# Down stage with one tile's norm per column group; later x requests, gate scalings in two stages, stores per column group

## The chip, the cores and the metric

The kernel runs on all 8 cores of one Trainium2 chip. The cores share no data while it runs; each gets its part of the input and writes its part of the output. The metric is the time of one execution on the device in microseconds (us), which the slowest core sets. A core has five engines that run their own instruction lists in order and meet by semaphores: PE (TensorE, matmuls), DVE (VectorE), ACT (ScalarE), POOL (GpSimd) and SP (SyncE, here only a DMA queue). POOL and ACT can request DMAs too.

## What is computed

One layer: a layernorm, a gated recurrence (a state of 64 x 64 that decays at every token) and a feed-forward block whose weights come as integers. The two results are multiplied and added to the input.

```python
xn = layernorm(x)                              # x: 4 x 4096 x 1024
q, k, v = xn @ Wq, xn @ Wk, xn @ Wv            # 64 columns each
g = sigmoid(xn @ Wg + bg)                      # one gate per token
S = decay * S + (k*g)[:, None] * (v*g)[None, :]   # token after token
s = (q @ S) @ Wo + bo
h = silu(xn @ w_gate.T / 127) * (xn @ w_up.T / 127)   # 3072 columns
f = h @ w_down.T / 127
out = x + s * silu(f)
```

## The kernel before, in words

Each core has 2048 tokens, half of one of the 4 sequences, and works on them as two halves of 1024 tokens (8 row tiles of 128). For the state at its first token, a core with the second half of a sequence also runs keys, values and gates of the 2048 tokens before (the `px` stages; the other cores do the same on zeros), which end in one matmul chain, `S0`.

A half goes through two big stages on PE. The **gate/up stage** makes h for 24 chunks of the 3072 columns, taken in pairs. The first pair of the first half is done in four plain blocks (`plain` 0 to 3, lines 301 to 325): block 0 and 1 take tokens 0 to 511 of chunk 0 and 1, block 2 and 3 take tokens 512 to 1023. All other pairs go through `win`, a scheme of seven block products in place of eight, four positions (quarters) to a pair. It needs sums of the weights (`S1` to `S4`, lines 523 to 543, DVE) and of the tokens (`TS_0`, `TS_1`, lines 716 to 741). Weight tile `gu` number n holds gate and up weights of chunk n; POOL requests it (lines 874 to 879) and five buffers take turns. The **down stage** multiplies h by w_down: for each of the 8 row tiles i two column groups of 512 columns, `down_0` and `down_1`, of 24 matmuls each (L390). Each group is evicted with a silu by ACT (`final_0`, `final_1`, L868), multiplied by DVE with the recurrence's result from PSUM banks 4 and 5 (L787) and added to the residual tile `xr` (L790), which SP loads with `res_load` and stores with `final_1`. Ahead of `down_1`, PE writes the recurrence's result of this row tile into banks 4 and 5 (two matmuls at L410); for that the products L787 of the row tile before must be done.

The x tiles of 128 tokens become columns of the normalized, transposed `xnT` in steps: `x_load` (SP, four buffers `xs`), `stats` (DVE: bn_stats L558 and L559, then L562, L564; POOL: a power L900), `norm` (DVE: a small product `nb`, L569; ACT: the scaled copy `xnt`, L806), `tr` (PE transposes, L424; DVE or, for every fourth tile, ACT copies them), `kvg` (PE: keys, values, gates, queries, L441). Tiles 0 to 7 go through them at the start of the program, tiles 8 to 15 during the first down stage.

The order is a list of (stage, number) that `stage_order()` writes out by hand. Every engine walks the same list and emits its own part of each stage, so a place in the list is a place in the queue of each engine that has a part in it. In the first down stage, `between[i]` holds what lies between the two column groups of row tile i, `behind[i]` what follows them. Before, `behind[0]` to `behind[3]` hold stats, norm, stats, norm of two tiles, and `final_1` of row tile i stands behind `down_0` of row tile i + 1. In `slots`, the list of a gate/up stage, position p holds what follows quarter p of `win`. `gates_1` makes the gates of 8 row tiles and, in the same stage, multiplies all their values and keys with them (L625, L627). Side matmuls (`tr`, `kvg`, `qkT`, `px`, `S0`, `score`, `recur`) alternate between PSUM banks 6 and 7, and each waits until the one two places before it has been read out.

## Time and profile before

| | |
|---|---|
| time, median of 3 runs | 576.28 us (576.02 to 576.5) |
| profiled execution | 575.9 us |
| its span on the slowest core, core 3 | 574.3 us |
| spans of cores 0 to 7 | 572.2, 569.2, 569.6, 574.3, 566.3, 572.4, 569.3, 572.9 us |
| PE busy on core 3 | 530.6 us, 92% of the span |
| DVE, ACT, POOL busy | 53%, 30%, 16% |
| chain that ended last | PE 81%, DVE 7%, DMA 5%, issue 4%, POOL 2%, ACT 1% |

The page lists core 3, the slowest. Its span runs from the first to the last instruction; the execution is 1.6 us longer. Positions below are microseconds from the span's start: plain blocks from 20 to 49, gate/up of the first half to 209, first down stage to 328, gate/up of the second half to 482, second down stage to 569. "Granted clock" is the share of full speed that PE was given; in each short stretch it is either 1 (2.4 GHz) or 0.5 (1.2 GHz).

### The profile page before, as it was taken

How to read it: one execution, taken by the hardware profiler on the slowest of the kernel's cores; microseconds unless marked ns; L12 is line 12 of the kernel's file. 1: busy time of each engine (PE TensorE's matmuls, PEld its weight loads, DVE VectorE, ACT ScalarE, POOL GpSimd, SP SyncE). 2: the span in 40 equal slices, each digit the busy share in tenths (PEclk: the TensorE clock that was granted, in tenths of full speed). 3: DMA queues.
4: the chain of work that ended last, by engine and by line, in shares of the span. 5: the costliest groups of instructions: out<-in, count | busy, mean ns of one | idle time of the engine just before them, and what ended most of it. 6: DMA issues, size and time to landing. Idle time of an engine off the chain costs nothing.

```text
span 574.3 us, 8446 instructions; the slowest of 8 cores (566.3 to 574.3 us)
## 1 busy us (share of the span) xinstructions
PE 530.6 (92%) x2784; PEld 249.2 (43%) x2784; DVE 304.9 (53%) x622; ACT 173.2 (30%) x274; POOL 93.3 (16%) x157
## 2 busy tenths in 40 slices
PE   0778999999999898977799999999999999999996
PEld 0344544445454443433455444444444444444442
DVE  4385676666667644443546275666666653222222
ACT  2342445555453312013200244333333342110110
POOL 2234332222226110000000021112111100000000
PEclk9989999999999999788899999999999999999999
DMA  5969789999997791441031075444455400112211
GB/s 157 189 111 157 119 133 158 154 156 159 159 172 125 136 227 53 148 146 75 37 111 74 37 163 92 76 73 75 79 86 85 81 1 2 73 75 110 111 73 73
DMA packets 25770, 62.03 MB, mean 108 GB/s; under 512 B 2879, under 2 KB 3007, under 8 KB 25728
## 3 DMA queue, kind: packets, MB, share of 16 engines
q0 software_dynamic: 18672, 36.19, 41.3%
q1 hardware_dynamic: 6912, 25.17, 12.4%
q8 instruction: 23, 0.38, 0.3%
q10 hardware_dynamic: 144, 0.14, 0.2%
q14 instruction: 19, 0.16, 0.1%
HBM read 89.28 MB, written 8.39 MB: 170 GB/s over the span
## 4 chain that ended last, share of the span: by engine, by line
PE 81%; DVE 7%; DMA 5%; issue 4%; POOL 2%; ACT 1%; DVEq 0%; ACTq 0%; POOLq 0%; SPq 0%
PE bank L328 46%; PE bank L390 27%; DMA xs<-xtm 3%; DMA gu<-wgu 2%; PE bank L410 2%; DVE bst L558 1%; DVE bst L559 1%; PE bank L460 1%; PE bank L441 1%; POOL rs L900 1%; DVE sg_all L787 1%; POOL t L913 1%; ACT sg_all L868 1%; PE bank L465 0%; DVE mv L562 0%
## 5 line engine op out<-in xcount | busy, mean ns | idle before, releaser
L390 PE MATMUL bank<-wd,hT 128*128 128x512 bf16 x768 | 177.0, 390 | 0.0
L328 PE MATMUL bank<-xs,S_w 128*128 128x512 f16 x552 | 140.7, 381 | 0.0
L390 PEld LDWEIGHTS bank<-wd,hT 128*128 128x128 bf16 x768 | 76.6, 100 | 95.0 <-issue 10.5
L328 PE MATMUL bank<-xnT,gu 128*128 128x512 f16 x368 | 94.6, 379 | 2.5 <-DVE hT L713 2.4
L328 PEld LDWEIGHTS bank<-xs,S_w 128*128 128x128 f16 x552 | 52.2, 98 | 60.5 <-issue 0.7
L876 POOL DMA_DIRECT2D gu<-wgu x48 | 26.1, 544 | 262.9 <-DVE S_w L532 161.8
L787 DVE TENSOR_TENSOR sg_all<-sg_all,bank 128x512 f32<-128x512 f32 x32 | 21.9, 684 | 83.0 <-ACT sg_all L868 80.9
L868 ACT ACTIVATE sg_all<-bank 128x512 f32<-128x512 f32 x32 | 18.8, 593 | 116.8 <-PE bank L390 116.8
L328 PEld LDWEIGHTS bank<-xnT,gu 128*128 128x128 f16 x368 | 34.5, 98 | 43.2 <-issue 3.9
L545 DVE SCALAR_TENSOR_TENSOR hT<-bank,sg_all 128x512 bf16<-128x512 f32 x69 | 47.3, 687 | 5.5 <-PE bank L328 4.3
L328 PE MATMUL bank<-xs,gu 128*128 128x512 f16 x184 | 47.3, 380 | 1.3 <-DVE m L763 1.3
L328 PE MATMUL bank<-xnT,S_w 128*128 128x512 f16 x184 | 47.2, 379 | 0.0
L753 DVE TENSOR_TENSOR bank<-bank,m 128x512 f32<-128x512 f32 x46 | 32.0, 698 | 26.7 <-PE bank L328 26.4
L763 DVE TENSOR_TENSOR m<-bank,m 128x512 f32<-128x512 f32 x46 | 31.4, 687 | 21.2 <-PE bank L328 21.1
L842 ACT ACTIVATE bank<-bank 128x512 f32<-128x512 f32 x46 | 26.8, 582 | 50.5 <-PE bank L328 50.4
L806 ACT ACTIVATE xnt<-xs,nb,rs 128x1024 f16<-128x1024 f32 x16 | 19.8, 1239 | 68.4 <-DVE nb L569 68.2
L526 DVE TENSOR_TENSOR S_w<-gu 128x1024 f16<-128x1024 f16 x23 | 15.9, 690 | 38.6 <-PE bank L328 25.3
L853 ACT ACTIVATE sg_all<-m 128x512 f32<-128x512 f32 x23 | 14.5, 630 | 64.3 <-DVE m L763 64.3
L845 ACT ACTIVATE m<-bank 128x512 f32<-128x512 f32 x46 | 27.5, 597 | 13.8 <-PE bank L328 13.8
L328 PEld LDWEIGHTS bank<-xnT,S_w 128*128 128x128 f16 x184 | 18.0, 98 | 21.7
L424 PE MATMUL bank<-con,xnt 128*128 128x128 f16 x128 | 11.4, 241 | 17.1 <-ACT xnt L806 16.3
L328 PEld LDWEIGHTS bank<-xs,gu 128*128 128x128 f16 x184 | 17.0, 98 | 21.1 <-issue 1.4
(106 smaller groups left out, 459.5 us busy)
## 6 DMA issues: line engine op xcount, KB each, us to landing
gu<-wgu POOLq DMA_DIRECT2D x96, 256.0 KB, 6.3
xs<-xtm SPq DMA_DIRECT2D x16, 512.0 KB, 6.5
xr<-xtm SPq DMA_DIRECT2D x16, 512.0 KB, 3.3
out<-xr SPq DMA_DIRECT2D x16, 512.0 KB, 2.7
wd<-wdt POOLq DMA_DIRECT2D x24, 256.0 KB, 10.2
xr<-xpfm POOLq DMA_DIRECT2D x8, 512.0 KB, 10.9
wa<-wall POOLq DMA_DIRECT2D x1, 388.0 KB, 9.6
con<-cst ACTq DMA_DIRECT2D x1, 139.0 KB, 6.9
```

The costliest lines, as they stand in the source:

```text
L328: mm = pe.matmul(out=out[:], lhsT=weight(d), rhs=moving(d), start=(start and d == 0), stop=(d == 3), skip_group_check=True)
L390: mm = pe.matmul(out=bank[2 * (i % 2) + dh][:], lhsT=hT[:, hcols(hc, (i % 8) * 128, 128)], rhs=wd[:, hc * 1024 + dh * 512:hc * 1024 + dh * ...
L526: v.tensor_tensor(out=S_w[0][:], in0=A_blk(g, 2, 1), in1=A_blk(g, 2, 2), op=OP.add).then_inc(dve_S, 1)
L545: v.scalar_tensor_tensor(out=hT[:, hcols((2 * g + r - 1) % NHC, (c - 1) * 512, 512)], in0=up, scalar=QS, in1=silu, op0=OP.mult, op1=OP.mul ...
L753: v.tensor_tensor(out=W_D[m][:], in0=W_A[m][:], in1=m5[m][:], op=OP.add).then_inc(dve_add, 1)
L763: v.tensor_tensor(out=m5[m][:], in0=W_A[m][:], in1=m5[m][:], op=OP.add).then_inc(dve_add, 1)
L787: v.tensor_tensor(out=gf[:, cols], in0=gf[:, cols], in1=bank[4 + dh][:], op=OP.mult).then_inc(dve_sg, 1)
L806: s.activation(out=xnt[i % 2][:], in_=xs[i % NXS][:], func=AF.Identity, scale=rs[:, i:i + 1], bias=nb[:, i:i + 1]).then_inc(act_norm, 1)
L842: s.activation(out=W_B[m][:], in_=W_A[m][:], func=AF.Copy).then_inc(act_seed, 1)
L845: s.activation(out=m5[m][:], in_=W_D[m][:], func=AF.Copy).then_inc(act_seed, 1)
L868: s.activation(out=gf[:, dh * 512:(dh + 1) * 512], in_=bank[2 * (i % 2) + dh][:], func=AF.Silu, scale=QS).then_inc(act_final, 1)
L876: g.dma_start(out=buf[:, 0:1024], in_=wgu[hc][:, 0:1024]).then_inc(ld_gate[idx % NGU], 16)
```

## The change

The list `order` is rewritten in five places, and four pieces of code follow:

- First down stage: norm of tile 8 + n moves behind the next eviction; one `norm` and one `stats` now stand behind each column group, where two of each stood behind the second one.
- Start: x tiles 4 to 7 are all requested when norms 0 to 3 are done (before: tiles 4 and 5 after norms 1 and 2). Gate/up tile 2 is requested behind the stats of tile 4, tile 3 behind those of tile 5, tile 4 where it was. `h` of plain block 0 moves ahead of the stats of tile 5, the stats of tile 7 behind `h` of block 1, and `h` of block 3 ahead of `TS_1`.
- `gates_1` keeps the four small instructions; the two products become stages `kvs_v` and `kvs_k` at positions 12 and 16 of the first gate/up list, 6 and 7 of the second.
- `S0` moves from position 42 to 43; residual tiles 0 and 1 are loaded at position 44.
- Each column group is stored by itself (256 KB in place of 512), and `res_load` waits for both stores of the tile that had its buffer.

```diff
-    behind = [[("score", 5), ("mask", 5), ("stats", 8), ("norm", 8), ("stats", 9), ("norm", 9)],
+    behind = [[("score", 5), ("mask", 5), ("stats", 8)],
+              [("norm", 9), ("x_load", 12), ("x_load", 13), ("stats", 10), ("score", 6), ("mask", 6), ("tr", 9)],
...
-    order += [("plain", 3), ("TS_1", 1), ("h", 3), ("kvg", 5), ("decay_2", 0)]
+    order += [("plain", 3), ("h", 3), ("TS_1", 1), ("kvg", 5), ("decay_2", 0)]
...
-    slots[42] += [("S0", 0)]
+    slots[43] += [("S0", 0)]
+    slots[44] += [("res_load", 0), ("res_load", 1)]
...
-                    v.wait_ge(dve_gate, 3 * i + 3)
+                elif stage in ("kvs_v", "kvs_k"):
                     half_of = lambda t, c0: bass.AP(t, c0, [[HCH * 128, 128], [128, HCH], [1, 64]])
                     per_token = lambda t: bass.AP(t, 8 * i, [[NCH, 128], [1, HCH], [0, 64]])
-                    v.tensor_tensor(out=half_of(kvs, 64), in0=half_of(kv, 64), in1=per_token(g8),
-                                    op=OP.mult)
-                    v.tensor_tensor(out=half_of(kvs, 0), in0=half_of(kv, 0), in1=per_token(gw8),
-                                    op=OP.mult).then_inc(dve_kvs, 1)
+                    if stage == "kvs_v":
+                        v.wait_ge(dve_gate, 3 * i + 3)
+                        v.tensor_tensor(out=half_of(kvs, 64), in0=half_of(kv, 64), in1=per_token(g8),
+                                        op=OP.mult)
+                    else:
+                        v.tensor_tensor(out=half_of(kvs, 0), in0=half_of(kv, 0), in1=per_token(gw8),
+                                        op=OP.mult).then_inc(dve_kvs, 1)
...
-                        y.wait_ge(act_norm, min(i - NXS + 2, 4) if i < 8 else i - NXS + 1)
+                        y.wait_ge(act_norm, 4 if i < 8 else i - NXS + 1)
...
-                        y.wait_ge(st_out[i % 2], 16 * (i // 2))
+                        y.wait_ge(st_out[i % 2], 32 * (i // 2))
...
-                elif stage == "final_1":
-                    y.wait_ge(dve_res, 2 * i + 2)
-                    y.dma_start(out=out[i * 128:(i + 1) * 128, :],
-                                in_=xr[i % 2][:]).then_inc(st_out[i % 2], 16)
+                elif stage in ("final_0", "final_1"):
+                    dh = int(stage == "final_1")
+                    cols = slice(dh * 512, (dh + 1) * 512)
+                    y.wait_ge(dve_res, 2 * i + dh + 1)
+                    y.dma_start(out=out[i * 128:(i + 1) * 128, cols],
+                                in_=xr[i % 2][:, cols]).then_inc(st_out[i % 2], 16)
```

ACT in the first down stage, row tiles 0 to 2, before. `sg_all<-bank0` is the eviction of the first column group of row tile 0, bank 1 its second, banks 2 and 3 those of row tile 1; `xnt0<-xs0` is the norm of tile 8, `xs1` that of tile 9.

```order
L868 ACTIVATE sg_all<-bank0 128x512
L806 ACTIVATE xnt0<-xs0,nb,rs 128x1024
L806 ACTIVATE xnt1<-xs1,nb,rs 128x1024
L868 ACTIVATE sg_all<-bank1 128x512
L811 ACTIVATE xnT<-bank6 128x8x128
L868 ACTIVATE sg_all<-bank2 128x512
L806 ACTIVATE xnt0<-xs2,nb,rs 128x1024
L806 ACTIVATE xnt1<-xs3,nb,rs 128x1024
L868 ACTIVATE sg_all<-bank3 128x512
```

The two norms stand between the two evictions of one row tile. The same place now:

```order
L878 ACTIVATE sg_all<-bank0 128x512
L878 ACTIVATE sg_all<-bank1 128x512
L816 ACTIVATE xnt0<-xs0,nb,rs 128x1024
L821 ACTIVATE xnT<-bank6 128x8x128
L878 ACTIVATE sg_all<-bank2 128x512
L816 ACTIVATE xnt1<-xs1,nb,rs 128x1024
L878 ACTIVATE sg_all<-bank3 128x512
L816 ACTIVATE xnt0<-xs2,nb,rs 128x1024
```

One norm stands behind each eviction, and norm 8 has moved behind the second eviction of row tile 0.

POOL at the start, before: the powers (`rs`) of x tiles 4 to 6, then the requests of gate/up tile 2 (two halves), the power of tile 7, the requests of tiles 3 and 4.

```order
L900 TENSOR_TENSOR rs<-ve,mhalf 128x1 x3
L876 DMA gu2<-wgu 128x1024
L878 DMA gu2<-wgu 128x1024
L900 TENSOR_TENSOR rs<-ve,mhalf 128x1
L876 DMA gu3<-wgu 128x1024
L878 DMA gu3<-wgu 128x1024
L876 DMA gu4<-wgu 128x1024
```

Now each of the first two requests stands behind one power:

```order
L910 TENSOR_TENSOR rs<-ve,mhalf 128x1
L886 DMA gu2<-wgu 128x1024
L888 DMA gu2<-wgu 128x1024
L910 TENSOR_TENSOR rs<-ve,mhalf 128x1
L886 DMA gu3<-wgu 128x1024
L888 DMA gu3<-wgu 128x1024
L910 TENSOR_TENSOR rs<-ve,mhalf 128x1 x2
L886 DMA gu4<-wgu 128x1024
```

The requests of tiles 2 and 3 have moved ahead of the powers of x tiles 5 and 6.

DVE between plain block 2 and `win`, before. `hT<-bank5` is h of plain block 2, `hT<-bank1` that of block 3; `xs2<-xnT` to `xs3<-xnT,xs1` is `TS_1`.

```order
L713 SCALAR_TENSOR_TENSOR hT<-bank5,sg_all 128x512
L598 CAST kv<-bank6 128x128
L599 COPY zo<-bank6 128x1
L600 TENSOR_SCALAR qtk<-bank6,pw 128x64
L734 TENSOR_TENSOR xs2<-xnT 128x2048
L536 TENSOR_TENSOR S_w2<-gu2,gu3 128x1024
L541 TENSOR_TENSOR S_w3<-gu2,S_w1 128x1024
L739 TENSOR_TENSOR xs3<-xnT,xs1 128x2048
L713 SCALAR_TENSOR_TENSOR hT<-bank1,sg_all 128x512
```

The same place now:

```order
L723 SCALAR_TENSOR_TENSOR hT<-bank5,sg_all 128x512
L605 CAST kv<-bank6 128x128
L606 COPY zo<-bank6 128x1
L607 TENSOR_SCALAR qtk<-bank6,pw 128x64
L723 SCALAR_TENSOR_TENSOR hT<-bank1,sg_all 128x512
L744 TENSOR_TENSOR xs2<-xnT 128x2048
L543 TENSOR_TENSOR S_w2<-gu2,gu3 128x1024
L548 TENSOR_TENSOR S_w3<-gu2,S_w1 128x1024
L749 TENSOR_TENSOR xs3<-xnT,xs1 128x2048
```

h of block 3 has moved ahead of the four sums, which stood before it.

## Rows read from the trace of the kernel before

**Rows 1.** Waits of PE, 209 to 330: total us, times, longest.

```profile
PE bank L410 <- DVE sg_all L787: 11.4, 4, 3.0
```

**Rows 2.** Stretches: length, PE, PEld, DVE, ACT, POOL busy; clock, DMA share, GB/s.

```profile
220.60:292.00 71.40, 59.97 (x301) 27.91 (x301) 31.66 (x77) 16.22 (x19) 4.42 (x8) 0.88 0.25 89
292.00:328.40 36.40, 36.40 (x196) 18.13 (x194) 18.20 (x39) 3.25 (x6) 0.00 (x0) 1.00 0.19 73
```

**Rows 3.** Timeline, first down stage: start, us, instruction, idle before and what ended it.

```profile
222.74 0.15 DVE L564 TENSOR_SCALAR ve<-mv 128x1 f32<-128x1 f32 x1
226.38 0.62 PE L424 MATMUL bank<-con,xnt 128*128 128x128 f16 x8
...
245.44 1.24 ACT L806 ACTIVATE xnt<-xs,nb,rs 128x1024 f16<-128x1024 f32 x1 [1.53 <-DVE nb L569]
...
247.27 0.69 DVE L787 TENSOR_TENSOR sg_all<-sg_all,bank 128x512 f32<-128x512 f32 x1 [1.98 <-ACT sg_all L868]
...
248.21 0.59 PE L410 MATMUL bank<-wo,outsa 65*128 65x512 bf16 x2 [2.99 <-DVE sg_all L787]
```

**Rows 4.** Chain that ended last, first down stage: start, us, piece.

```profile
229.57 1.01 PE bank L410 x2
230.59 7.70 PE bank L390 x24
...
248.80 6.87 PE bank L390 x24
...
284.53 6.34 PE bank L390 x24
...
292.00 5.18 PE bank L390 x24
...
298.55 0.43 PE bank L410 x2
```

**Rows 5.** The same chain at the program's start.

```profile
17.05 12.13 DMA xs<-xtm
...
35.85 0.55 POOL rs L900
...
36.94 9.11 DMA gu<-wgu
```

**Rows 6.** Timeline of the program's start, SP, PE and DVE.

```profile
15.02 4.39 SPq L945 DMA_DIRECT2D xs<-xtm  x4
...
31.00 3.44 PE L321 MATMUL bank<-xnT,gu 128*128 128x512 f16 x8 [2.48 <-DMA gu<-wgu]
...
46.13 0.69 DVE L526 TENSOR_TENSOR S_w<-gu 128x1024 f16<-128x1024 f16 x1 [3.26 <-DMA gu<-wgu]
...
53.87 1.14 PE L328 MATMUL bank<-xnT,gu 128*128 128x512 f16 x4 [2.37 <-DVE hT L713]
```

**Rows 7.** Two stretches of the start, columns as in rows 2.

```profile
32.20:35.80 3.60, 3.36 (x22) 1.81 (x20) 3.16 (x9) 2.54 (x3) 1.61 (x3) 0.73 0.00 0
...
54.60:58.10 3.50, 3.50 (x17) 2.12 (x16) 0.00 (x0) 1.18 (x2) 0.12 (x1) 0.51 1.08 163
```

**Rows 8.** Timeline around the gate scalings, DVE and PE.

```profile
77.52 0.69 DVE L625 TENSOR_TENSOR kvs<-kv,g 128x512 bf16<-128x512 bf16 x1
...
80.20 1.02 PE L328 MATMUL bank<-xs,gu 128*128 128x512 f16 x4 [1.31 <-DVE m L763]
```

**Rows 9.** Timeline around S0, DVE and PE.

```profile
190.16 1.28 DVE L763 TENSOR_TENSOR m<-bank,m 128x512 f32<-128x512 f32 x2
...
190.38 0.67 PE L473 MATMUL bank<-kvp 128*64 128x64 bf16 x16 [1.61 <-DVE kvp L685]
```

**Rows 10.** DMA issues (count, KB, median us to landing), and the last store's stretch.

```profile
xr<-xtm SPq DMA_DIRECT2D x16, 512.0 KB, 3.3
out<-xr SPq DMA_DIRECT2D x16, 512.0 KB, 2.7
...
572.20:573.70 1.50, 0.00 (x0) 0.00 (x0) 0.00 (x0) 0.00 (x0) 0.00 (x0) 0.93 0.86 347
```

More of the change, by code:

```diff
@@ L45, in stage_order @@
     order += [("x_load", i) for i in range(4, 8)]
-    order += [("plain", 0), ("stats", 4), ("norm", 4), ("stats", 5), ("h", 0), ("norm", 5),
-              ("stats", 6), ("gu_load", 2), ("stats", 7)]
-    order += [("plain", 1), ("tr", 4), ("kvg", 0), ("norm", 6), ("h", 1), ("gu_load", 3),
+    order += [("plain", 0), ("stats", 4), ("gu_load", 2), ("norm", 4), ("h", 0),
+              ("stats", 5), ("gu_load", 3), ("norm", 5), ("stats", 6)]
+    order += [("plain", 1), ("tr", 4), ("kvg", 0), ("norm", 6), ("h", 1), ("stats", 7),
               ("tr", 5), ("kvg", 1), ("norm", 7), ("tr", 6), ("kvg", 2),
@@ L58, in stage_order @@
     slots[9] = [("gates_1", 0)]
+    slots[12] = [("kvs_v", 0)]
+    slots[16] = [("kvs_k", 0)]
     for i in range(16):
@@ L78, in stage_order @@
     order += [("x_load", 8 + i) for i in range(NXS)]
-    between = [[("recur", 4)], [("recur", 5), ("tr", 8)], [("recur", 6), ("tr", 10)],
-               [("recur", 7), ("tr", 12)], [("tr", 14), ("kvg", 9)], [("kvg", 11), ("kvg", 12), ("TS_0", 12)],
-               [("kvg", 14), ("TS_1", 12)], [("qkT", 8)]]
-    behind = [[("score", 5), ("mask", 5), ("stats", 8), ("norm", 8), ("stats", 9), ("norm", 9)],
-              [("score", 6), ("mask", 6), ("tr", 9), ("x_load", 12), ("stats", 10), ("norm", 10),
-               ("x_load", 13), ("stats", 11), ("norm", 11)],
-              [("score", 7), ("mask", 7), ("tr", 11), ("x_load", 14), ("stats", 12), ("norm", 12),
-               ("x_load", 15), ("stats", 13), ("norm", 13)],
-              [("tr", 13), ("kvg", 8), ("stats", 14), ("norm", 14), ("stats", 15), ("norm", 15)],
-              [("tr", 15), ("kvg", 10)], [("kvg", 13)], [("kvg", 15)], [("qkT", 9)]]
+    between = [[("recur", 4)], [("norm", 8), ("stats", 9), ("recur", 5), ("tr", 8)],
+               [("norm", 10), ("x_load", 14), ("stats", 11), ("recur", 6), ("tr", 10)],
+               [("norm", 12), ("stats", 13), ("recur", 7), ("tr", 12)],
+               [("norm", 14), ("stats", 15), ("tr", 14), ("kvg", 9)],
+               [("kvg", 11), ("kvg", 12), ("TS_0", 12)], [("kvg", 14), ("TS_1", 12)], [("qkT", 8)]]
+    behind = [[("score", 5), ("mask", 5), ("stats", 8)],
+              [("norm", 9), ("x_load", 12), ("x_load", 13), ("stats", 10), ("score", 6), ("mask", 6), ("tr", 9)],
+              [("norm", 11), ("x_load", 15), ("stats", 12), ("score", 7), ("mask", 7), ("tr", 11)],
+              [("norm", 13), ("stats", 14), ("tr", 13), ("kvg", 8)],
+              [("norm", 15), ("tr", 15), ("kvg", 10)], [("kvg", 13)], [("kvg", 15)], [("qkT", 9)]]
     for i in range(HCH):
-        order += [("res_load", i), ("down_0", i)]
+        if i >= 2:
+            order.append(("res_load", i))
+        order.append(("down_0", i))
         if i > 0:
@@ L101, in stage_order @@
     slots[4].append(("gates_1", 1))
+    slots[6].append(("kvs_v", 1))
+    slots[7].append(("kvs_k", 1))
     for k in range(HCH):
@@ L951, in _ @@
                     if i >= 2:
-                        y.wait_ge(st_out[i % 2], 16 * (i // 2))
+                        y.wait_ge(st_out[i % 2], 32 * (i // 2))
                     y.dma_start(out=xr[i % 2][:],
                                 in_=xtm[i * 128:(i + 1) * 128, :]).then_inc(ld_res[i % 2], 16)
-                elif stage == "final_1":
-                    y.wait_ge(dve_res, 2 * i + 2)
-                    y.dma_start(out=out[i * 128:(i + 1) * 128, :],
-                                in_=xr[i % 2][:]).then_inc(st_out[i % 2], 16)
-            y.wait_ge(st_out[0], 16 * 8)
-            y.wait_ge(st_out[1], 16 * 8)
+                elif stage in ("final_0", "final_1"):
[4 more added lines that the diff above has]
+                                in_=xr[i % 2][:, cols]).then_inc(st_out[i % 2], 16)
+            y.wait_ge(st_out[0], 32 * 8)
+            y.wait_ge(st_out[1], 32 * 8)
     return nc
```

## The prediction

> **What bounds the kernel now.** I read the cores first (the table above): 566.3 to 574.3 us, and core 3, the slowest, is the profiled one. Its page gives PE 92% busy, and the chain that ended last is 81% PE. So a gain must be PE time: a wait of PE that goes, or a stretch in which PE ran at the lower of its two clock levels.
>
> The waits of PE by stretch come next. In the first down stage there is one kind, and it is large: PE stood four times at L410, the first matmul of a second column group, for DVE's L787, 11.4 us in all [rows 1]. The stretches show the same place from the other side: from 220.6 to 292.0 PE was busy 59.97 of 71.40 us at a mean granted clock of 0.88, and in the following 36.4 us it never idled and had the full clock [rows 2]. Both stretches do the same matmuls for each row tile, except for the side work of x tiles 8 to 15.
>
> The timeline tells why [rows 3]. ACT works through its list in order. The eviction of the second column group (L868) stands behind two norms (L806). The second norm starts only at 245.44, since DVE has to finish two sets of statistics before it. DVE's product L787, which waits for the eviction, follows at 247.27, and only then is the bank free that PE's L410 writes: PE had waited 2.99 us. After each such wait the clock falls to 1.2 GHz for a while: the same 24 matmuls that take 5.18 us undisturbed took 7.70, 6.87 (twice) and 6.34 us [rows 4].
>
> **The change part by part.** All terms are on core 3 and against its span of 574.3 us.
>
> *Norms in the down stage.* In the new list of ACT one norm follows each eviction, and the second group's eviction is due right after its matmuls. I follow row tile 0. The statistics of tile 8 were done at 222.89 and PE started the transposes of tile 8 at 226.38 [rows 3]; both stay where they are. DVE now does L787 right behind those statistics (the eviction is over by then, since the matmuls ended some 6 us before the transposes: one group of 5.18 us and side work), so the bank is free near 223.6. PE asks for it behind the transposes, at about 227.0: over 3 us to spare. What is late next would be the transposes themselves: the norm of tile 8 comes behind L787 and L790, at about 224.5, takes 1.24 us [rows 3] and ends near 225.8, 0.6 us before them. That is the smallest margin I find; followed in the same way, the later norms have 1.5 us and more, because their statistics are taken one column group earlier. So the four waits go (11.4), with them the slow groups (7.70 + 6.87 + 6.87 + 6.34 less 4 x 5.18 = 7.1 us) and the slow pairs at L410 (two of 1.01 us and two of 0.59 instead of 0.43, 1.5 us) [rows 4]: **19.9 us**. The bounds are 18.5 (without the pairs) and 20.1 (the stretch rebuilt from undisturbed pieces).
>
> *The head.* Before, the chain ran through x tile 5, which took 12.13 us from request to landing, through the statistics, a power on POOL (0.55 us), and then POOL's request for gate/up tile 3, which stood behind the powers of tiles 4 to 7 and went out only at 36.94; its data took 9.11 us [rows 5]. DVE waited 3.26 us for it at L526, its product for plain block 3 (L713) came late, and PE stood 2.37 us for that until 53.87 [rows 6]. Right behind that wait PE was busy for 3.50 us at a granted clock of 0.51 [rows 7], worth 1.7 us. Meanwhile the DMA engines had been idle from 32.2 to 35.8 [rows 7]. Now tiles 2 and 3 are requested behind the powers of x tiles 4 and 5, some 5 us sooner, into that idle time, and h of block 3 stands ahead of the T sums. Both edits end the same wait: I take 2.37 + 1.7 = 4.1 us. Against that: the readout that frees the bank for cw now stands behind the T sums, at most 0.3 us for PE; and norm 5 stands directly behind its own statistics, so POOL's 0.55 us is no longer covered by h of block 0, 0.3 us of it on DVE's chain to plain block 2.
>
> The four x tiles 4 to 7 went out from 15.02 on [rows 6]; now they go out together behind norm 3, at about 18.4, so the first comes up to 3.4 us later. PE's wait of 2.48 us for gate/up tile 1 [rows 6] should vanish, but I count nothing for it: DVE's chain from x tile 5 to the last transpose sets when plain block 2 starts, and it gets no shorter. How far the landings shift the trace of before cannot show. I bound it by 2 us late (x tile 5, the one on the chain, was requested at 17.05, so it loses less than the first) and 2 us early, since gate/up tile 1 leaves the engines sooner when no x tile is beside it. I take zero, between them. The nearest row is the transfer with both queues busy: 12.13 us [rows 5].
>
> On that sharing the Trainium skill, page "DMA: Bandwidth & Descriptors", section "Queues, rings and completion order", says that each DMA engine takes turns between the queues it has work for. By that rule the earlier gate/up tiles would slow x tiles 6 and 7, and the head would come out as in rival A; the 12.13 us above agree with it in direction.
>
> PE now idles in longer pieces between the transposes of tiles 4 to 7, so a new spell at the lower clock may fall on plain block 2. I put in half of one such spell, 0.8 us. The head gives 4.1 - 0.3 - 0.3 - 0.8, **2.7 us**.
>
> *Gate scalings.* The two products of 0.69 us each (L625, L627) stood before px 1 and L763 on DVE, and PE waited 1.31 us for L763 [rows 8]. Now they stand behind the first quarters of the next two window groups, where DVE waits for PE anyway. **1.3 us**, bounds 0 and 1.3. In the second half PE did not wait there, so nothing changes.
>
> *S0 one window later.* Before, PE stood 1.61 us for kvp and then ran S0's 16 matmuls (0.67 us), during which DVE did the first L763 (done near 190.85) that the next window needs [rows 9]. Now PE waits for that L763 instead and S0 lies open behind the window: a **loss of 0.5 us**, bounds 0 and 0.67.
>
> *Stores and residual loads.* In the down stages stores lie beside PE work. Only the last counts: 512 KB took 2.7 us to land [rows 10], of which the data moved in 1.5 us (572.2 to 573.7). Half the bytes save **0.7 us**, bounds 0 and 0.75. Residual tiles 0 and 1 come before x tiles 8 to 11 on SP; DVE's old wait for them was beside PE work: nothing.
>
> Sum: 19.9 + 2.7 + 1.3 - 0.5 + 0.7 = 24.1 us. The profiled span of 574.3 becomes 550.2, the execution of 575.9 becomes 551.8; the median of the runs shown, 576.28, lies 0.4 above that execution, hence **552.2 us**. Another core may become the slowest: core 5 (572.4 us) has the same four waits and a shorter wait in the head, which puts it within a microsecond of that.
>
> **The rivals.**
> A. *The head gives it back*: x tiles 4 to 7 land later, DVE's chain starts up to 2 us later and the low clock falls on plain block 2. Then the head's 2.7 us become 0 to -2: 555 to 557, say 556. For it: the chain of before begins with x tile 5's landing [rows 5]. Against it: the idle DMA time that is now used. On the clock the Trainium skill, page "TensorE: Matmul & The Clock Gate", section "Why this matters for your kernels", advises against idle gaps between bursts; the four slow groups agree with it, and by that rule A gains weight.
> B. *The head gives more*: the freed bandwidth lands x tile 5 two microseconds earlier, and the 2.48 us at plain block 1 become a real gain: 552.2 - 2.5 = 549.7.
> C. *The eviction still waits* (the change does not do what it says): the one norm that stays ahead holds up first-group evictions or transposes, and half of the 19.9 stays: 562. Against it: the margins above.
> D. *Slower*: res_load(i) on SP now stands behind the store of the first group of tile i - 1, which leaves one row tile, 2 x 5.18 + 0.43 = 10.8 us, until DVE needs it. A residual tile lands in 3.3 us [rows 10]. From 10.8 us on each of 14 tiles would stall PE, and from 12.5 us (24.1 / 14 = 1.7 more each) the kernel would be slower than before; at 13 us it would give 583. For it: an x tile of the same size took 12.13 us in the head. Against it: the DMA engines are 0.19 to 0.25 busy in the down stage [rows 2].
>
> **How the numbers follow.** Forecast 0.62 (own range 550.4 to 554), A 0.17, B 0.12, C 0.06, D 0.02, no change 0.01. Faster by over 0.2% (about what a measurement of this kernel can tell from no change): forecast, A, B and C, 0.97; same 0.01; slower 0.02. The range from 549 to 557.5 takes in A and most of B and the bounds of the small terms, and leaves out C, D and the far end of B.
>
> **What would show it.** Right: no wait of PE at the wo matmuls between 205 and 290; granted clock 1.0 and 5.18 us per 24 matmuls throughout that stage, which then lasts about 99 us instead of 119; no wait of PE for DVE's L763 near 75 us; a wait for h of block 3 that is gone; the last store landing about 2.0 us after its issue. Wrong: a transpose of tile 8, 10 or 12 that waits for ACT; clock spells of 0.5 between 36 and 50 us; x tile 5 landing after 30 us; residual loads that end a wait of DVE. If the stage shortens by less than 18 us the forecast fails, whatever the head does.

## The result, and the profile after

The changed kernel takes 559.86 us (median of 4 runs, 558.51 to 560.54) where the kernel before took 576.39 (576.02 to 576.77): a ratio of 0.971, with a 95% interval of 0.9688 to 0.9733. The forecast was 552.2 us and its range ended at 557.5, so the gain is 16.5 us where 24.1 had been worked out.

The profiled execution took 560.5 us. The slowest core is now core 6, and core 3, the slowest of before, is in the middle; in the other three runs the slowest were cores 0, 7 and 5. The rows below are from the view of the cores (span and mean granted clock); positions in the rows of the changed kernel are on core 6 unless said otherwise.

```profile
core 3: 554.8 us, clock 0.991
...
core 5: 550.6 us, clock 0.991
core 6: 559.0 us, clock 0.986
```

**The down stage** came out as worked out. The first row is the stretch of the whole first down stage (columns as in [rows 2]), the second the only wait of PE over 0.1 us in it, from the view of waits:

```profile
214.60:313.50 98.90, 98.37 (x536) 49.08 (x545) 51.87 (x122) 20.97 (x26) 5.23 (x10) 1.00 0.34 105
```

```profile
PE bank L397 <- issue: 0.2, 1, 0.2
```

The stage lasts 99 us in place of 117 to 120, PE never waits at the wo matmuls as it did in [rows 1], and the granted clock is 1.00, where 71 us of the old stage had 0.88 [rows 2].

**The start** came out the other way. The timeline of the changed kernel around the transposes of x tiles 4 and 5 (start, length, instruction, idle time before it and what ended it; the first row is SP's request of four x tiles):

```profile
18.02 2.00 SPq L955 DMA_DIRECT2D xs<-xtm  x4
```

```profile
28.71 0.69 DVE L565 BATCH_NORM_STATS2 bst<-xs 128x6 f32<-128x512 f32 x1 [8.23 <-DMA xs<-xtm]
...
31.54 0.69 DVE L723 SCALAR_TENSOR_TENSOR hT<-bank,sg_all 128x512 bf16<-128x512 f32 x1
...
32.15 0.68 DVE L565 BATCH_NORM_STATS2 bst<-xs 128x6 f32<-128x512 f32 x1
...
33.06 0.61 PE L431 MATMUL bank<-con,xnt 128*128 128x128 f16 x8 [2.89 <-ACT xnt L816]
...
35.12 1.24 ACT L816 ACTIVATE xnt<-xs,nb,rs 128x1024 f16<-128x1024 f32 x1 [2.20 <-DVE nb L576]
...
36.74 1.01 ACT L821 ACTIVATE xnT<-bank 128x1024 f16<-128x1024 f16 x1
...
38.01 1.01 PE L431 MATMUL bank<-con,xnt 128*128 128x128 f16 x8 [3.65 <-ACT xnT L821]
```

```profile
35.10:45.40 10.30, 6.54 (x48) 5.68 (x49) 7.51 (x23) 5.12 (x5) 2.84 (x6) 0.50 0.70 110
```

DVE waits for x tile 4 until 28.71. The same row of the same core in the kernel before:

```profile
22.52 0.69 DVE L558 BATCH_NORM_STATS2 bst<-xs 128x6 f32<-128x512 f32 x1 [3.10 <-DMA xs<-xtm]
```

That is 6.2 us earlier; on core 3, from which the prediction was worked out, it was 25.42 before and is 27.42 now. PE then waits twice, 2.89 us for norm 4 and 3.65 us for ACT's copy of the transposed tile 4 (L821). That copy stands behind norm 5, and norm 5 is late because the statistics of tile 5 come behind h of plain block 0. From 35.1 to 45.4 the clock is at the lower of its two levels (last row), over the transposes and gates of tiles 5 to 7. Before, core 6 had one such spell, 3.4 us from 29.2 on, and core 3 two, from 30.8 and from 54.6, the second behind the wait for h of block 3 [rows 6] and [rows 7]; that wait is gone.

**The gate/up stage** has new waits. In [rows 8] PE waited 1.31 us for the scalings; that is gone, but PE now waits for DVE's L763, the last two rows from the timeline and the view of PE's waits from 60 to 200:

```profile
118.20 0.69 DVE L533 TENSOR_TENSOR S_w<-gu 128x1024 f16<-128x1024 f16 x1 [6.12 <-DMA gu<-wgu]
...
119.65 1.02 PE L335 MATMUL bank<-xs,S_w 128*128 128x512 f16 x4 [1.10 <-DVE bank L763]
```

```profile
PE bank L335 <- DVE m L773: 3.2, 3, 2.7
PE bank L335 <- DVE bank L763: 2.6, 2, 1.5
```

DVE had stood 6.12 us for a gate/up tile (L533), and L763 came behind it. The first of the two rows of waits holds the longest one, **at S0**, where [rows 9] had 1.61 us:

```profile
192.25 1.23 DVE L695 TENSOR_TENSOR kvp<-kvp,t 128x1024 bf16<-128x1024 bf16 x1
193.39 1.28 DVE L773 TENSOR_TENSOR m<-bank,m 128x512 f32<-128x512 f32 x2
...
194.22 1.02 PE L335 MATMUL bank<-xs,gu 128*128 128x512 f16 x4 [2.68 <-DVE m L773]
...
198.16 1.02 PE L480 MATMUL bank<-kvp 128*64 128x64 bf16 x16
```

PE stands until DVE is through with the px gates, and S0's matmuls come later by themselves; on this core they took 1.02 us instead of 0.67, in a stretch at half clock, and six of the eight cores have such a spell there. **The last store** answers [rows 10] with 2.0 us for 256 KB.

To see all cores at once, I measured six stretches on each core from the starts of PE's instructions and took the mean of the eight cores: A from plain block 0 to kvg 4 (the first side work behind plain block 2), B to px 0, C to px 2, D to px 15 (the last), E to the first down matmul, F the first down stage; the tail runs from the last matmul to the end. The second half (154.4 and 86.5 us) is the same in all. Each line is one profiled execution; the time is the median of the runs, leaving out one of x_early (656.6 us) and one of mix_wd (652.5 us) in which the cores of one die had a granted clock of only 0.82 to 0.85.

| kernel | A | B | C | D | E | F | tail | time |
|---|---|---|---|---|---|---|---|---|
| before | 23.9 | 20.8 | 15.1 | 90.3 | 35.9 | 118.8 | 5.3 | 576.4 |
| changed | 27.6 | 19.1 | 13.7 | 92.3 | 38.0 | 99.0 | 4.7 | 559.9 |
| s0_back | 27.5 | 19.1 | 13.7 | 92.5 | 36.5 | 99.0 | 4.7 | 558.4 |
| x_early | 25.7 | 19.1 | 13.7 | 92.0 | 38.1 | 99.0 | 4.7 | 557.4 |
| stats5_first | 25.9 | 19.1 | 13.7 | 92.6 | 37.9 | 99.0 | 4.8 | 557.7 |
| head_as_before | 23.0 | 19.1 | 13.7 | 92.0 | 38.0 | 99.0 | 4.8 | 555.6 |
| down_alone | 23.6 | 20.0 | 15.1 | 90.9 | 36.0 | 99.0 | 5.4 | 555.1 |
| kvs_alone | 23.0 | 21.1 | 13.7 | 92.1 | 35.9 | 119.0 | 5.3 | 576.0 |
| px_small | 27.7 | 19.1 | 13.7 | 90.3 | 38.1 | 99.0 | 4.7 | 556.4 |
| mix | 23.6 | 19.1 | 13.7 | 91.6 | 36.3 | 99.0 | 4.7 | 553.2 |
| mix_wd | 23.9 | 19.1 | 13.7 | 90.3 | 42.9 | 100.2 | 4.7 | 559.6 |
| start_wd | 23.7 | 19.7 | 13.7 | 90.3 | 42.4 | 100.2 | 4.7 | 561.8 |
| mix_res | 23.4 | 19.1 | 13.7 | 92.0 | 36.0 | 99.0 | 4.7 | 553.5 |
| mix_res_wd | 23.6 | 19.1 | 13.7 | 90.9 | 35.6 | 99.0 | 4.7 | 551.5 |

The first two lines are the whole result: F gave 19.8, B 1.7, C 1.4 and the tail 0.6 us, and A took 3.7, D 1.9 and E 2.0 back. C, and F with the new list outside mix_wd and start_wd, repeat to 0.1 us; A and D differ by some tenths from one execution to the next in their mean, and by 2 to 4 us between cores. By core, D was 90.28 us on all but one in the kernel before, and 90.8 to 94.1 in the changed one.

### The profile page after: what moved, and what is told of

Read it like the earlier page. It is cut to its first block, busy times and chain, and to the rows that moved or that the text cites. A ratio compares the mean times of both kernels' runs of the same rounds, so it can differ in the third digit from the quotient of the medians.

```text
span 559.0 us, 8459 instructions; the slowest of 8 cores (550.6 to 559.0 us)
## 1 busy us (share of the span) xinstructions
PE 523.1 (94%) x2765; PEld 249.3 (45%) x2784; DVE 303.9 (54%) x622; ACT 173.5 (31%) x274; POOL 93.5 (17%) x157
## 4 chain that ended last, share of the span: by engine, by line
PE 83%; DMA 8%; DVE 4%; issue 3%; POOL 1%; ACT 1%; DVEq 0%; POOLq 0%; ACTq 0%; SPq 0%
PE bank L335 44%; PE bank L397 29%; DMA gu<-wgu 5%; DMA xs<-xtm 3%; PE bank L448 2%; PE bank L417 1%; PE bank L431 1%; DVE bst L565 1%; PE bank L467 1%; DVE bst L566 1%; PE bank L328 1%; PE bank L321 1%; POOL t L923 1%; ACT xnt L816 1%; PE bank L502 0%
## 5 line engine op out<-in xcount | busy, mean ns | idle before, releaser
L397 PE MATMUL bank<-wd,hT 128*128 128x512 bf16 x749 | 168.0, 379 | 1.1 <-issue 0.2
L397 PEld LDWEIGHTS bank<-wd,hT 128*128 128x128 bf16 x768 | 74.7, 98 | 89.0
L886 POOL DMA_DIRECT2D gu<-wgu x48 | 26.2, 546 | 261.5 <-DVE S_w L539 143.2
L878 ACT ACTIVATE sg_all<-bank 128x512 f32<-128x512 f32 x32 | 19.1, 595 | 123.8 <-PE bank L397 123.8
L763 DVE TENSOR_TENSOR bank<-bank,m 128x512 f32<-128x512 f32 x46 | 31.7, 698 | 21.9 <-PE bank L335 21.6
L533 DVE TENSOR_TENSOR S_w<-gu 128x1024 f16<-128x1024 f16 x23 | 15.9, 690 | 45.8 <-DMA gu<-wgu 27.3
L431 PE MATMUL bank<-con,xnt 128*128 128x128 f16 x128 | 12.7, 259 | 22.4 <-ACT xnt L816 17.9
L816 ACT ACTIVATE xnt<-xs,nb,rs 128x1024 f16<-128x1024 f32 x16 | 19.8, 1240 | 40.6 <-DVE nb L576 40.3
L855 ACT ACTIVATE m<-bank 128x512 f32<-128x512 f32 x46 | 27.5, 597 | 12.9 <-PE bank L335 12.9
```

What stands on the lines that cost most here:

```text
L397: mm = pe.matmul(out=bank[2 * (i % 2) + dh][:], lhsT=hT[:, hcols(hc, (i % 8) * 128, 128)], rhs=wd[:, hc * 1024 + dh * 512:hc * 1024 + dh * ...
L431: mm = pe.transpose(out=ps.bitcast(F16)[:, dc * 128:(dc + 1) * 128], in_=xnt[i % 2][:, dc * 128:(dc + 1) * 128], identity=id16)
L763: v.tensor_tensor(out=W_D[m][:], in0=W_A[m][:], in1=m5[m][:], op=OP.add).then_inc(dve_add, 1)
L816: s.activation(out=xnt[i % 2][:], in_=xs[i % NXS][:], func=AF.Identity, scale=rs[:, i:i + 1], bias=nb[:, i:i + 1]).then_inc(act_norm, 1)
L855: s.activation(out=m5[m][:], in_=W_D[m][:], func=AF.Copy).then_inc(act_seed, 1)
L878: s.activation(out=gf[:, dh * 512:(dh + 1) * 512], in_=bank[2 * (i % 2) + dh][:], func=AF.Silu, scale=QS).then_inc(act_final, 1)
```

## The experiments

**Does the down stage stand by itself?** The kernel before with the new lists `between` and `behind`, and nothing else:

```diff
-    behind = [[("score", 5), ("mask", 5), ("stats", 8), ("norm", 8), ("stats", 9), ("norm", 9)],
+    behind = [[("score", 5), ("mask", 5), ("stats", 8)],
...
```

> The kernel before with nothing but the new order of norms and stats in the first down stage. My theory: the four waits at the wo matmuls and their slow groups go, and no other stage changes: the stage lasts 99 us in place of 117 to 120, time 576.5 - 19.8 = 556.7. Rival (a part of this gain in the changed kernel came from the residual loads ahead of the stage or the smaller stores): a wait stays in the stage, 558 to 560.

It took 555.1 us, ratio 0.9637 (0.9614 to 0.966), and F is 99.0 us on average with the full clock, on its slowest core in this row:

```profile
208.20:307.10 98.90, 98.21 (x537) 49.19 (x547) 52.73 (x124) 20.96 (x26) 5.47 (x10) 1.00 0.36 120
```

So this one part is worth 20.4 us (575.5 before in the same group of runs), and it is faster than the whole change. All the rest together, which I had put at a gain of 4.2 us, costs 4 to 5 us (4.8 by the two times, 4.2 by the two ratios). The question is where.

**The start.** Three kernels undo parts of it in the changed kernel. The waits of the x requests alone:

```diff
-                        y.wait_ge(act_norm, 4 if i < 8 else i - NXS + 1)
+                        y.wait_ge(act_norm, min(i - NXS + 2, 4) if i < 8 else i - NXS + 1)
```

> The changed kernel with the waits of the x requests as before: x tiles 4 and 5 go out behind norms 1 and 2. My theory: x tile 4 lands near 25 in place of 28.2 and plain block 2 starts some 3 us sooner (about 42 in place of 45.4 on core 6); POOL's requests that wait for plain blocks 2 and 3 go out as much sooner, so the queue of weight loads is not behind any more and PE's waits for L763 in the gate/up stage (1.1 to 1.5 us each, on six of eight cores) go: 4 to 5 us less, about 555. Rival (the waits in gate/up come from the new places of the gate scalings on DVE and not from the head): only the head's 3 us come back, the L763 waits near 119 and 160 stay, about 557. Second rival (x tiles and gate/up tile 1 share the same bandwidth, so what one gains the other loses): plain block 1 waits for gate/up tile 1 again, about 559.

557.4 us, ratio 0.9665 (0.9632 to 0.9699). A is 1.9 us shorter, and PE's waits between 22 and 50 us have changed hands; the two longest on the slowest core, core 7:

```profile
PE bank L328 <- DMA gu<-wgu: 3.4, 1, 3.4
PE bank L431 <- DVE xnT L582: 2.0, 1, 2.0
```

Gate/up tile 1 is waited for again, as in [rows 6], on all eight cores, presumably because it now shares the DMA engines with x tiles 4 and 5: that is the second rival, and it takes a part of what the earlier landing gives. The wait for ACT's copy (L821), 2.6 to 3.7 us on every core of the changed kernel, is 0.7 us or less here, though the order of the statistics is the changed one: that wait needs both edits. And my idea that the later waits for L763 were a late start handed on fell: D stays at 92.0 us.

The order of DVE's statistics alone, with the requests as in the change:

```diff
-    order += [("plain", 0), ("stats", 4), ("gu_load", 2), ("norm", 4), ("h", 0),
-              ("stats", 5), ("gu_load", 3), ("norm", 5), ("stats", 6)]
+    order += [("plain", 0), ("stats", 4), ("gu_load", 2), ("norm", 4), ("stats", 5),
+              ("gu_load", 3), ("h", 0), ("norm", 5), ("stats", 6), ("stats", 7)]
```

> The changed kernel with DVE's order at the start as before: stats of x tile 5 ahead of h of plain block 0, stats of tile 7 behind those of tile 6. The requests stay where they are. My theory: in the changed kernel norm 5 comes behind h and an uncovered power, stands ahead of the copy of tile 4's transpose on ACT, and so makes PE wait 3.65 us at the transpose of tile 5; now that wait should shrink to about 1.5 us and plain block 2 start 2 us sooner: about 557.5. Rival (the landing of x tile 4 and 5 sets everything): plain block 2 starts as late as in the changed kernel, about 560.

557.68 us, ratio 0.9668 (0.9631 to 0.9705). A is 1.7 us shorter. The wait for L821 shrank less than expected, though; PE's two longest from 22 to 50 us on core 5 (x tile 4 landed late here too):

```profile
PE bank L431 <- ACT xnt L816: 3.1, 2, 2.9
PE bank L431 <- ACT xnT L821: 3.0, 1, 3.0
```

The half-clock spell became shorter too: 6.8 us on six cores, where six had 10.2.

The whole start as before, but h of block 3 still ahead of the T sums:

```diff
-    order += [("plain", 0), ("stats", 4), ("gu_load", 2), ("norm", 4), ("h", 0),
-              ("stats", 5), ("gu_load", 3), ("norm", 5), ("stats", 6)]
+    order += [("plain", 0), ("stats", 4), ("norm", 4), ("stats", 5), ("h", 0), ("norm", 5),
+              ("stats", 6), ("gu_load", 2), ("stats", 7)]
...
-                        y.wait_ge(act_norm, 4 if i < 8 else i - NXS + 1)
+                        y.wait_ge(act_norm, min(i - NXS + 2, 4) if i < 8 else i - NXS + 1)
```

> The changed kernel with the whole start as before (waits of the x requests, order of stats, gate/up requests behind the powers), only h of plain block 3 stays ahead of the T sums. My theory: plain block 2 starts near 41 as before, half clock there is gone, and the late gate/up tile 3 costs PE little because h of block 3 is ahead of the sums; the gate/up stage runs without waits for L763. About 555. Rival (the early requests of gate/up tiles 2 and 3 were what the change gained in the head): PE waits 2 to 3 us for h of block 3 again and a spell at half clock follows, about 558.5.

555.62 us, ratio 0.964 (0.9604 to 0.9676), and A is 23.0 us, 4.6 less than in the change. B stays at 19.1: with h ahead of the sums, plain block 3's readers do not wait even though gate/up tile 3 is requested late. So of the five edits of the start, that one move of h is what B's 1.7 us came from, and the others are what A lost. The forecast for D in this run was wrong again: 92.0 us.

**S0.** The changed kernel with S0 where it was:

```diff
-    slots[43] += [("S0", 0)]
+    slots[42] += [("S0", 0)]
```

> The changed kernel with S0 at position 42 again. My theory: in the changed kernel PE waits 2.2 to 2.7 us for DVE's first product m behind the long px gates chain, and S0's 16 matmuls (0.67 us) no longer lie in that hole; on six of eight cores a 3.41 us spell at half clock follows. With S0 back PE should wait 1.6 us for kvp as before, without the spell, and the stretch from the last px to the first down group should last about 36 us in place of 36.5 to 38.8. Time 2 us less: about 558. Rival (the late gate/up weights make DVE's chain late, not the place of S0): the hole stays 2.2 to 2.7 us, only 0.7 us come back, about 559.

558.37 us, ratio 0.968 (0.9644 to 0.9715). E is 36.5 us, 1.4 less. On core 3:

```profile
191.99 1.23 DVE L695 TENSOR_TENSOR kvp<-kvp,t 128x1024 bf16<-128x1024 bf16 x1
193.13 1.28 DVE L773 TENSOR_TENSOR m<-bank,m 128x512 f32<-128x512 f32 x2
193.36 0.66 PE L480 MATMUL bank<-kvp 128*64 128x64 bf16 x16 [1.64 <-DVE kvp L695]
...
193.96 1.03 PE L335 MATMUL bank<-xs,gu 128*128 128x512 f16 x4
```

S0 is back in the hole, which is 1.64 us again, and the next window follows without a wait. Only core 7 shows a half-clock spell behind it. What is left of E over the 35.9 of before is 0.6 us; mix_res (below) puts 0.3 of it on the residual loads.

**Why D grew.** Two explanations were left: the scalings at their new places hold DVE up, or the queue of weight loads can't follow a faster PE. First the scalings alone, in the kernel before:

```diff
+    slots[12] = [("kvs_v", 0)]
+    slots[16] = [("kvs_k", 0)]
...
```

> The kernel before with nothing but the gate scalings in two stages. In the changed kernel the stretch from px 0 to px 2 lost 1.4 us on every core, and the one from px 2 to the last px gained 0.5 to 3.8 us over the 90.3 of before, with every start that was tried. Theory A (the queue of weight loads is the bound there: what PE gains before it waits for later): px 0 to px 2 is 13.7 us in place of 15.1, and of these 1.4 us 0.3 to 1 are lost again on some cores at waits for L763 that end with a late weight tile; the slowest core, which started late, 1 us faster: 575.5. Theory B (the scalings at their new places hold DVE up): the later stretch grows by 1 to 2 us on every core, time within 0.5 us of 576.5. Theory C (neither; other edits do it): 90.3 us everywhere, 575.

575.98 us, ratio 1.0011 (0.9992 to 1.003): nothing. C is 1.4 us shorter on every core, and D 1.7 us longer on average (0 to 3.8; the profiled execution, 579.4 us, is the slowest of its ten). By itself this fits A and B alike, C not. So the second one takes load off the queue and leaves DVE's order as in the change:

```diff
-                    g.dma_start(out=xp[i % 2], in_=xpfm[i]).then_inc(ld_xp[i % 2], 16)
+                    w = NDC * 256 if i < 2 else 256
+                    g.dma_start(out=xp[i % 2][:, 0:w], in_=xpfm[i][:, 0:w]).then_inc(ld_xp[i % 2], 16)
```

> The changed kernel, but from the third on each load of the earlier tokens (px_load) brings only 256 of its 2048 columns, so the values and gates from these tokens are wrong; all other work is there. 6 loads of 512 KB become 64 KB, 2.7 MB less for the queue of weight loads between 60 and 180 us. Theory A (that queue is the bound in the gate/up stage): the waits of PE for L763 before 180 us go on every core, the stretch from px 2 to the last px is 90.3 us as before, and the slowest core gains 3 to 4 us: about 556.5. Theory B (DVE's order with the gate scalings is the cause): the stretch stays 91 to 94 us, about 560.

556.42 us, ratio 0.9667 (0.965 to 0.9685), and D is 90.28 us on all eight cores. The rows are what DVE waited for between 60 and 180 us, L526 before being L533 after: the kernel before (a view that the prediction did not use), the changed kernel, and this one.

```profile
DVE S_w L526 <- PE bank L328: 11.3, 5, 2.3
DVE S_w L526 <- DMA gu<-wgu: 9.6, 3, 3.9
```

```profile
DVE S_w L533 <- DMA gu<-wgu: 25.9, 6, 6.2
...
DVE S_w L533 <- PE bank L335: 3.8, 2, 2.1
```

```profile
DVE S_w L533 <- PE bank L335: 17.0, 8, 2.3
```

In the kernel before, three of eight weight sums already waited for their tile and not for PE; the tiles just came early enough that PE did not have to wait in turn. In the change it is six of eight, and with lighter loads none, on any core. So this stretch is bounded by how fast the weight tiles land behind one another on POOL's queue; what limits that is open (last section). The queues of the three kernels over the same 120 us (issues, size, median time to landing), before, changed, px_small:

```profile
DMA packets 9017, 18.16 MB, mean 151 GB/s; under 512 B 1021, under 2 KB 1021, under 8 KB 9005
...
gu<-wgu POOLq DMA_DIRECT2D x34, 256.0 KB, 8.5
```

```profile
DMA packets 9051, 18.57 MB, mean 155 GB/s; under 512 B 1024, under 2 KB 1024, under 8 KB 9038
...
gu<-wgu POOLq DMA_DIRECT2D x34, 256.0 KB, 11.6
```

```profile
DMA packets 9330, 16.58 MB, mean 138 GB/s; under 512 B 1050, under 2 KB 1818, under 8 KB 9317
...
gu<-wgu POOLq DMA_DIRECT2D x35, 256.0 KB, 7.8
```

**Putting it together.** The changed kernel with the early x requests, DVE's order of before at the start, S0 at 42, and the early gate/up requests kept (the edits of x_early, stats5_first and s0_back in one):

> The changed kernel with the early x requests and DVE's order of the start as before, S0 at 42, and the requests of gate/up tiles 2 and 3 behind the powers of x tiles 4 and 5 as in the changed kernel. If the late x requests and the order of stats cost the head, and the early gate/up requests gain something, the start should be at least as short as with the whole start as before (23.0 us from plain block 0 to kvg 4 on average over the cores) and the time 555.6 - 1.4 = 554. If the early gate/up requests themselves cost (they run beside x tiles 6 and 7 or make POOL late for a power), the start is 1 to 2 us longer and the time 556.

553.18 us, ratio 0.9616 (0.9588 to 0.9644). A is 23.6, no shorter than with the late requests (23.0), E 36.3.

Then the load on the queue, with all work in place. First too much of it: seven down-stage weights moved behind the loads of the earlier tokens.

```diff
-        order += [("wd_load", n) for n in range(NHC) if 6 + n * 3 // 2 == pos]
+        order += [("wd_load", n) for n in range(NHC) if (6 + 3 * n if n < 8 else 21 + n) == pos]
```

> The kernel of run mix, and the 24 requests of down-stage weights spread otherwise: 8 of them (15 before) up to position 28, while the earlier tokens are still being loaded, then one at each position to 44. All work is there. Theory A (the queue of weight loads is the bound in the gate/up stage, as the run with smaller px loads said): the waits for L763 before 180 us go, the stretch from px 2 to the last px is 90.3 us on every core in place of 90.3 to 93.3, and the slowest core gains 2 to 3 us: about 551. Against it: the later loads may hold up the first weights of the second half, and the first down group waits for the last weight tile, which would cost 1 to 3 us ahead of the down stage and give 553 to 555.

559.6 us, ratio 0.9708 (0.9688 to 0.9729). D is 90.28 on all cores, as theory A says, and E is 6.6 us longer than in mix. PE's two longest waits from 60 to 320 us on core 6:

```profile
PE bank L335 <- DVE bank L763: 4.6, 2, 2.7
PE bank L397 <- DMA wd<-wdt: 3.3, 1, 3.3
```

What was moved is late at its new place: the L763 waits now stand behind px 15, and the first down group waits for the last weight tile. Every core also has one or two half-clock spells between 181 and 217 us, where mix has none. The warning in the expectation was right and too mild.

The same load with the start of head_as_before:

```diff
-    order += [("plain", 0), ("stats", 4), ("gu_load", 2), ("norm", 4), ("stats", 5),
-              ("gu_load", 3), ("h", 0), ("norm", 5), ("stats", 6), ("stats", 7)]
+    order += [("plain", 0), ("stats", 4), ("norm", 4), ("stats", 5), ("h", 0), ("norm", 5),
+              ("stats", 6), ("gu_load", 2), ("stats", 7)]
```

> The same, but with the start of the kernel before (requests of gate/up tiles 2 and 3 behind the powers of tiles 6 and 7), h of plain block 3 still ahead of the T sums. It differs from run mix_wd only in where POOL requests gate/up tiles 2 and 3. If the early requests gain what the prediction put on them, this is 1 to 2 us slower than mix_wd; if the move of h alone takes away the wait of plain block 3's readers, both are within 0.7 us of one another.

561.79 us, ratio 0.9754 (0.9733 to 0.9775), 2.2 us slower than mix_wd. B is 0.6 us longer on average (up to 2.5 on one core), so the early gate/up requests are worth something where tile 3 comes late; the other 1.6 us of the difference I can't place.

The residual loads back behind the x tiles, in mix:

```diff
-    slots[44] += [("res_load", 0), ("res_load", 1)]
...
+        order += [("res_load", i), ("down_0", i)]
```

> The kernel of run mix with the loads of residual tiles 0 and 1 where they were before, behind the loads of x tiles 8 to 11. In run mix they go out right behind the last px, near 171 to 177, and land beside the last weight loads of the gate/up stage. Theory (they take bandwidth from gate/up tiles that DVE waits for): the waits for L763 near 183 go and the stretch from the last px to the down stage is 35.9 to 36.1 us on every core in place of 35.9 to 37.2; time 553.2 - 0.6 = 552.6. Rival (residual loads are free there, as the prediction took them): 553.2; and if DVE now waits for the residual tiles at the first down group, some tenths more.

553.49 us, ratio 0.9629 (0.96 to 0.9658). E fell to 36.0 as expected, on every core but one to what it was before; the time did not follow; D came out 0.4 longer in this execution, about what it varies by. At last the same with the down-stage weights requested up to three positions later:

```diff
-        order += [("wd_load", n) for n in range(NHC) if 6 + n * 3 // 2 == pos]
+        order += [("wd_load", n) for n in range(NHC) if 6 + n * 13 // 8 == pos]
```

> The same, and the down-stage weights requested a little later: the last at position 43 in place of 40, so that three fewer of 256 KB are asked for by position 36. Theory A (the queue is the bound up to the last px, but there is room behind): the stretch from px 2 to the last px comes down from 90.3 - 93.3 to 90.3 - 91.5 us and nothing is lost behind it, because three loads and not seven move; 551 to 552. Against it: the room behind is taken by the first gate/up tiles of the second half and x tiles 8 to 11, as run mix_wd showed with seven loads; then 553 to 554.

551.47 us, ratio 0.9575 (0.9552 to 0.9598): the fastest, about 8 us below the changed kernel. The edit is smaller than its expectation says: by the list, at no place have more than two requests fewer gone out, and one fewer by position 36. D is 90.3 us on five cores and 90.8 to 92.5 on three, E 35.6. On its slowest core PE's two longest waits from 60 to 320 us are

```profile
PE bank L477 <- DVE kvp L692: 1.3, 1, 1.3
PE bank L332 <- DVE bank L760: 0.9, 1, 0.9
```

## Why the prediction was wrong

**One core for eight.** Every term was worked out on core 3. Its span came out at 554.8 us where 550.2 was forecast: 3.0 us of the 4.6 too many lie in D, for which there was no term, and 2.0 in the head. The other 4.2 us are those by which core 6 was slower still; core 5, which I had named as the likely next, was the fastest. The slowest core was another one in each of the four runs, so a sum over the waits of one core is the sum for the slowest one only by luck.

**Norms in the down stage: right.** 19.9 us forecast; 20.1 on core 3, 19.8 on average over the cores, 20.4 by the time of down_alone. The smallest margin, the transposes of tile 8, held: no transpose waits for ACT on any core.

**The head: wrong in sign.** Forecast a gain of 2.7; A and B together lost 2.0 on average over the cores, and on core 3 gained 0.7. The step that failed is the one that said how far the landings shift can't be read, took zero and bounded it by 2 us. DVE's statistics of tile 4 moved from 25.42 to 27.42 on core 3 and by 6.2 us on core 6. A part of that is the start of plain block 0, which moves from one execution to the next; counted from there, they come 3.1 us later on average over the cores (1.2 to 5.2). Two things were wrong there. I argued over tile 5, as the chain of before did, but when four tiles go out together behind norm 3, the chain begins at tile 4, whose request moved most. And I worked the head out on the one core that had a long wait to lose, though four of the eight cores had none there over 0.5 us: for them the change of the start was nearly all cost. A is 26.2 to 29.2 us over the cores now, where it was 22.5 to 25.2. A second piece was priced at 0.3 us as DVE's time for an uncovered power. It is ACT that pays: norm 5 stands ahead of the copy that PE's next transpose waits for. With the statistics in their old order, in stats5_first, A is 1.7 us shorter, 0.7 of it in that wait. The third is the clock: half a spell, 0.8 us, was put in, and on core 6 the spell covered everything from the transpose of tile 5 to plain block 2, one of the signs that I had named for being wrong. The Trainium skill, page "TensorE: Matmul & The Clock Gate", section "Why this matters for your kernels", advises against idle gaps between bursts; the granted clock of 0.50 behind the two waits agrees. What was right is the move of h: on core 3, B went from 22.9 to 19.1 us, 3.8 of the 4.1 forecast. But I gave that gain to two edits at once, the early gate/up requests and the move of h, and the second alone brings it.

**Rival A** was this case, with its mechanism (x tiles 4 to 7 later, low clock) and a chance of 0.17, but its price of 2.7 to 4.7 us was that of the head alone, for which 4.7 came true on average; D and E were not in it. The rule of the Trainium skill, page "DMA: Bandwidth & Descriptors", section "Queues, rings and completion order", on turns between queues, by which I let the earlier gate/up tiles slow x tiles 6 and 7, was not what decided: gate/up tile 2 is requested at 31.21 on core 6, and on no core does DVE wait for an x tile behind tile 4.

**Gate scalings: the wait went and the gain with it.** C shortened by 1.4 as forecast (1.3), and D gave it all back, shown by kvs_alone; px_small shows that late weight tiles took it. The failed step is "Now they stand ... where DVE waits for PE anyway": in the kernel before, DVE's L526 waited 9.6 us for weights and 11.3 us for PE from 60 to 180 us. I had taken a stage with PE fully busy for a stage that PE alone bounds, though the page of before has its DMA engines at nine tenths from 86 to 172 us, a hint though no proof (last section).

**S0: wait right, size wrong.** Forecast a loss of 0.5, bounds 0 and 0.67; s0_back gives 1.4. The hole grew from 1.61 to 2.2 to 2.7 us, since the wait now ends with DVE's product m behind kvp and not with kvp, S0's 0.67 us came on top, and six cores paid a half-clock spell that the bound had no room for.

**Residual loads, priced at nothing: 0.3 us** from E of mix against mix_res, and at most the 0.6 us of s0_back against before. I named DVE's wait for them and not whom their 1 MB would delay: weight tiles in flight. **Tail: right**, 0.6 for 0.7. **Rivals B, C and D** did not occur. A residual tile does end a wait of DVE on four cores, once near 240 us, of 0.4 to 1.1 us; it was named as a sign of being wrong, but F is 99 us on every core and PE waits for nothing there.

The sum by the table: 19.8 - 2.0 - 0.5 (C less D) - 2.0 (E) + 0.6 and 0.2 for an earlier start of plain block 0 is 16.1 on average over the cores, against 24.1.

## What to carry to other kernels

PE without a wait is not yet PE as the bound: look at what ended the waits of the engine that feeds it, and if part of them ended with a DMA, a gain ahead of that stretch may be given back there. Delaying the first of several requests so that all go out together delays its landing: here the first request went out 2.5 to 4.5 us later over the cores and its tile was used about 3 us later on average. An instruction that moves later counts on every in-order queue behind it, here on ACT rather than on DVE. A sum for a program on several cores has to be made for each of them. A part that gains by itself should be run by itself: here it was faster than the whole.

## What was not expected of the hardware

The DMA share says little on room. It is the last figure but one of these rows of stretches, of the kernel before over D and of px_small over 90 us of the same work:

```profile
82.80:173.10 90.30, 90.30 (x592) 44.84 (x591) 56.30 (x118) 44.92 (x73) 25.46 (x48) 1.00 1.05 159
```

```profile
80.00:170.00 90.00, 90.00 (x590) 44.77 (x589) 57.60 (x119) 44.80 (x73) 25.46 (x48) 1.00 0.99 132
```

1.05 and 0.99, where one moved 159 GB/s and made DVE wait for weights and the other moved 132 and did not. The time to landing says more: 7.8 us where none of eight sums waits for its tile, 8.5 where three do, 11.6 in the changed kernel, where six do.

Nor do the GB/s by themselves. In mix_wd, from 180 to 220 us, when SP's loads ran beside POOL's, the core moved 173 GB/s, more than the 151 to 155 of the kernels that waited. The lines of its two queues, POOL's first (packets, MB, the time of the packets as a share of 16 engines):

```profile
DMA packets 3204, 6.90 MB, mean 173 GB/s; under 512 B 363, under 2 KB 363, under 8 KB 3201
...
q0 software_dynamic: 2625, 4.76, 79.6%
q1 hardware_dynamic: 576, 2.10, 16.4%
```

The line of POOL's queue in the kernel before, from 60 to 180 us:

```profile
q0 software_dynamic: 9005, 18.01, 99.0%
```

By the time of their packets POOL's loads moved about 150 GB/s in both windows and SP's about 320 (4.76 MB in 79.6% and 2.10 MB in 16.4% of 40 us; 18.01 MB in 99.0% of 120 us). The MB are those written on the core: the kernel keeps weights and earlier tokens in DRAM as 4-byte numbers, which POOL's loads turn into 2-byte ones, while SP's are not converted. So the 173 GB/s are a mixture and do not show room for more of POOL's loads. Whether the conversion, the bytes read or the queue sets their pace, no run here separates; none put part of the weights on another queue.
